# Row maxima turned whole, then split into two fp16 parts by VectorE, in a windowed-attention kernel

**Profiler page.** One profiled execution on the slowest core, in us unless ns is written; L12 is line 12 of the kernel. 1 busy time (PEld: TensorE's weight loads), 2 busy tenths in 40 slices (PEclk: granted clock), 3 DMA queues, 4 the chain that ended last, 5 costly groups with the idle time before them and its releaser, 6 DMA issues. The chain is left out here.

```text
span 6013.9 us, 112536 instructions
## 1 busy us (share of the span) xinstructions
PE 5506.1 (92%) x31662; PEld 2061.3 (34%) x31662; DVE 4564.8 (76%) x11509; ACT 3739.7 (62%) x8085; POOL 3681.0 (61%) x6550
## 2 busy tenths in 40 slices
PE   5999998987999998969999999969999989899998
PEld 3222333433223333442223324332233334344443
DVE  6888886557888885558888875478888865477776
ACT  5777776336777774356777773367777753355555
POOL 5777775126777772147777761167777741266666
PEclk7999999987999999979999999969999999888899
DMA  3111111122111111122111111121111111111111
GB/s 72 41 40 40 40 40 38 47 60 46 40 40 40 40 40 44 44 62 42 40 40 40 40 32 53 42 65 40 40 40 40 40 39 46 43 46 42 40 45 32
DMA packets 330230, 262.75 MB, mean 44 GB/s; under 512 B 89744, under 2 KB 288208, under 8 KB 329680
## 3 DMA queue, kind: packets, MB, share of 16 engines
q1 hardware_dynamic: 329680, 256.35, 18.6%
HBM read 69.39 MB, written 50.33 MB: 20 GB/s over the span
## 5 line engine op out<-in xcount | busy, mean ns | idle before, releaser
L1105 DVE TENSOR_REDUCE mx<-ps 128x1 f32<-128x512 f32 x4096 | 2543.4, 683 | 399.1 <-PE ps L643 389.1
L910 ACT ACTIVATE work<-ps 128x512 f32<-128x512 f32 x4096 | 2109.1, 601 | 400.3 <-PE ps L635 391.0
L643 PE MATMUL ps<-work 64*128 64x512 f16 x4096 | 1456.1, 389 | 70.3 <-DMA work<-parts 30.6
L635 PE MATMUL ps<-work 64*128 64x512 f16 x4096 | 1348.9, 380 | 0.0
L629 PE MATMUL ps<-work 64*128 64x512 f16 x4096 | 1275.6, 380 | 4.5 <-issue 4.2
L1405 POOL TENSOR_TENSOR cv_acc<-cv_acc,cv_tmp 128x192 f32<-128x192 f32 (+1 forms) x1792 | 1125.3, 628 | 0.0
L1399 POOL TENSOR_SCALAR cv_tmp<-vT,cw 128x192 f32<-128x192 f32 (+1 forms) x2048 | 893.7, 440 | 319.7 <-POOL cv_acc L1405 319.7
L672 PE MATMUL ps<-work,vaug 128*20 128x512 f32 x8192 | 1080.7, 600 | 1.7 <-ACT work L910 1.7
L973 ACT ACTIVATE work<-ps,cols 128x512 f32<-128x512 f32 x512 | 351.8, 687 | 759.4 <-PE ps L762 755.8
L1314 POOL TENSOR_TENSOR lnr<-mv,konst 128x4 f32<-128x4 f32 (+1 forms) x224 | 45.5, 203 | 1038.1 <-DVE mv L1055 1038.1
L643 PEld LDWEIGHTS ps<-work 64*128 64x128 f16 x4096 | 381.0, 94 | 694.5 <-DVE mx L1105 449.3
(11 more groups left out here) (131 smaller groups left out, 7126.7 us busy)
## 6 DMA issues: line engine op xcount, KB each, us to landing
work<-parts SPq DMA_DIRECT2D x4096, 32.0 KB, 2.0
work<-in_x SPq DMA_DIRECT2D x128, 128.0 KB, 2.7
xn_scratch<-work SPq DMA_DIRECT2D x128, 128.0 KB, 2.4
imgT<-xn_scratch SPq DMA_DIRECT2D x128, 128.0 KB, 2.8
imgT<-in_x SPq DMA_DIRECT2D x128, 128.0 KB, 2.7
x_scratch<-imgT SPq DMA_DIRECT2D x128, 128.0 KB, 2.3
att<-x_scratch SPq DMA_DIRECT2D x32, 512.0 KB, 4.3
out<-work SPq DMA_DIRECT2D x32, 512.0 KB, 3.5
```

What stands on the lines that cost most here:

```text
L635: pe.matmul(a_bank(n), units[rows, :], qmax[rows, t.T.q % 2, h, :], start=False, stop=True, tile_position=(HALF * odd, 0), skip_group_chec ...
L643: pe.matmul(v_bank(n), qcat[rows, win.q, mh, P * mi:P * mi + P], kcat[rows, win.q, mh, :], start=True, stop=True, tile_position=(HALF * od ...
L910: act.activation(probs[:, (U * t.nT + u) % PROBS, :], a_bank(n), ACT.Exp).then_inc(s_ae, 1)
L1105: dve.tensor_reduce(mx[:, win.q % 2, odd, 0, unit:unit + 1], v_bank(n), AX.X, ALU.max, negate=True) \
```

**Old kernel.**

- median of 3 runs: 6005.08 us (6004.24 to 6016.35)
- profiled execution: 6016.04 us, span 6013.9 us
- PE busy: 5506.1 us (92%)
- VectorE (DVE) busy: 4564.8 us (76%)
- ScalarE (ACT) busy: 3739.7 us (62%)
- GpSimd (POOL) busy: 3681.0 us (61%)
- 560 to 660 us, inside the attention stage: PE 96.78, DVE 88.93, ACT 75.65, POOL 76.93 of 100 us

**Computes.**

```python
qw = to_win(q) * scale            # windows x 4 heads x 512 tokens x 16
kw = to_win(k)
attn = jax.nn.softmax(jnp.einsum('whnd,whmd->whnm', qw, kw), axis=-1)
o = jnp.einsum('whnm,whmd->whnd', attn, vw) + lepe
```

**Patch.** Before, VectorE splits the 128x16 maxima on the partitions of the queries at the end of group 0 (a scaled fp16 copy, then the rest in f32); PE turns the 32 columns in group 1 into a corner of the V projection's bank in ScalarE's ring, and ScalarE copies the 32x128 rows, scaled, to fp16. After, PE turns the 16 unsplit columns in group 1 into a bank of VectorE's ring, which has its own place there behind the four maxima tiles of group 1; VectorE, at the end of its group 1, reads the 16x128 rows from PSUM twice and writes the two fp16 parts. ScalarE's copy is gone, and the V projection's bank is given back by the copy to `vT`.

```diff
-                if g == 1 and (t.L or t.R):
-                    if t.L:
-                        a["v", t.nL] = na
-                    if t.R:
-                        a["max_rows", t.nR] = na
+                if g == 1 and t.L:
+                    a["v", t.nL] = na
                     na += 1
+                if g == 1 and t.R:
+                    v["max_rows", t.nR] = nv
+                    nv += 1
...
-        mx = sb("mx", [P, 2, 2, 2, U // 2])
-        mxh = sb("mxh", [P, 2, U // 2], FP16)
-        mxb = sb("mxb", [2 * U, P], FP16)
+        mx = sb("mx", [P, 2, U])
+        mxr = sb("mxr", [U, 2, P], FP16)
...
-                            for odd in range(2):
-                                sp.dma_start(qmax[HALF * odd:HALF * odd + 2, t.R.q % 2, :, :],
-                                             mxb[U * odd:U * odd + U, :]).then_inc(s_mrow, DMA)
+                            for low in range(2):
+                                sp.dma_start(qmax[low:P:HALF, t.R.q % 2, :, :], mxr[:, low, :]).then_inc(s_mrow, DMA)
...
-                    if not t.R:
-                        mm.then_inc(s_af, 1)
+                    mm.then_inc(s_af, 1)
...
-                    pe.wait_ge(s_mxs, t.nR + 1)
-                    pe.transpose(a_bank(n)[0:2 * U, 3 * P:4 * P], mx[:, t.R.q % 2].rearrange("p a h i -> p (a h i)"),
-                                 ident[:, :]).then_inc(s_af, 1)
+                    n = v_no["max_rows", t.nR]
+                    pe.wait_ge(s_ve, v_free(n))
+                    pe.wait_ge(s_ve, v_emptied(v_no["max", t.nR, U - 1]))
+                    pe.transpose(v_bank(n)[0:U, 0:P], mx[:, t.R.q % 2, :], ident[:, :]).then_inc(s_vf, 1)
...
-                def store_max_rows(t):
-                    n = a_no["max_rows", t.nR]
-                    act.wait_ge(s_af, filled(n))
-                    act.wait_ge(s_mrow, 2 * DMA * t.nR + DMA)
-                    act.mul(mxb[:, :], a_bank(n)[0:2 * U, 3 * P:4 * P], 1 / MAXUNIT).then_inc(s_ae, 1)
...
                 def split_max(t):
-                    m = mx[:, t.R.q % 2]
-                    dve.wait_ge(s_ve, v_emptied(v_no["max", t.nR, U - 1]))
-                    dve.tensor_scalar(mxh[:, :, :], m[:, :, 0, :], 1 / MAXUNIT, None, ALU.mult).then_inc(s_mh, 1)
+                    n = v_no["max_rows", t.nR]
+                    rows = v_bank(n)[0:U, 0:P]
+                    dve.wait_ge(s_vf, filled(n))
+                    dve.wait_ge(s_mrow, 2 * DMA * t.nR + DMA)
+                    dve.tensor_scalar(mxr[:, 0, :], rows, 1 / MAXUNIT, None, ALU.mult).then_inc(s_mh, 1)
                     dve.wait_ge(s_mh, t.nR + 1)
-                    dve.scalar_tensor_tensor(out=m[:, :, 1, :], in0=mxh[:, :, :], scalar=-MAXUNIT, in1=m[:, :, 0, :],
-                                             op0=ALU.mult, op1=ALU.add).then_inc(s_mxs, 1)
+                    dve.scalar_tensor_tensor(out=mxr[:, 1, :], in0=rows, scalar=1 / MAXUNIT, in1=mxr[:, 0, :],
+                                             op0=ALU.mult, op1=ALU.subtract).then_inc(s_ve, 1)
...
-                        if g == 0 and t.R:
+                        if g == 1 and t.R:
                             split_max(t)
```

More of the change, by code:

```diff
@@ L309, in build @@
         s_dz, s_set, d_set = sem("zeros_set"), sem("constants_set"), sem("d_zeros_set")
-        s_ve, s_mh, s_mxs = sem("v_banks_emptied"), sem("max_high"), sem("max_split")
+        s_ve, s_mh = sem("v_banks_emptied"), sem("max_high")
         s_lo, s_rec = sem("low_part"), sem("recip_done")
@@ L490, in slot @@
                                 sp.wait_ge(s_kset, 2 * (b + 1))
-                            sp.wait_ge(s_ae, a_emptied(a_no["max_rows", t.nR]))
+                            sp.wait_ge(s_ve, v_emptied(v_no["max_rows", t.nR]))
                             if t.nR >= 2:
@@ L688, in project_v @@
                                        tile_position=(0, HB * a), skip_group_check=True)
-                    if not t.R:
-                        mm.then_inc(s_af, 1)
+                    mm.then_inc(s_af, 1)
                 def turn_max(t):
-                    n = a_no["max_rows", t.nR]
-                    if not t.L:
-                        pe.wait_ge(s_ae, a_free(n))
-                    pe.wait_ge(s_mxs, t.nR + 1)
-                    pe.transpose(a_bank(n)[0:2 * U, 3 * P:4 * P], mx[:, t.R.q % 2].rearrange("p a h i -> p (a h i)"),
-                                 ident[:, :]).then_inc(s_af, 1)
+                    n = v_no["max_rows", t.nR]
+                    pe.wait_ge(s_ve, v_free(n))
+                    pe.wait_ge(s_ve, v_emptied(v_no["max", t.nR, U - 1]))
+                    pe.transpose(v_bank(n)[0:U, 0:P], mx[:, t.R.q % 2, :], ident[:, :]).then_inc(s_vf, 1)
                 def turn_v(t):
@@ L929, in store_v @@
                         act.copy(grid(v_own[:, :], t.L), grid(a_bank(n)[:, 0:VH], t.L)[:, :, 1:65])
-                    a = act.copy(vT[:, :], a_bank(n)[:, 0:VH])
-                    if not t.R:
-                        a.then_inc(s_ae, 1)
-                def store_max_rows(t):
-                    n = a_no["max_rows", t.nR]
-                    act.wait_ge(s_af, filled(n))
-                    act.wait_ge(s_mrow, 2 * DMA * t.nR + DMA)
-                    act.mul(mxb[:, :], a_bank(n)[0:2 * U, 3 * P:4 * P], 1 / MAXUNIT).then_inc(s_ae, 1)
+                    act.copy(vT[:, :], a_bank(n)[:, 0:VH]).then_inc(s_ae, 1)
                 def store_v_by_key(t):
@@ L957, in slot @@
                             store_v(t)
-                        if g == 1 and t.R:
-                            store_max_rows(t)
                         if g == 3 and t.L:
@@ L1100, in tile_max @@
                     if unit == 0 and win.g >= 2:
-                        dve.wait_ge(s_af, filled(a_no["max_rows", win.g - 2]))
+                        dve.wait_ge(s_vf, filled(v_no["max_rows", win.g - 2]))
                     for place, odd in ((0, 1), (1, 0)):
@@ L1104, in tile_max @@
                         dve.wait_ge(s_vf, filled(n))
-                        dve.tensor_reduce(mx[:, win.q % 2, odd, 0, unit:unit + 1], v_bank(n), AX.X, ALU.max, negate=True) \
+                        dve.tensor_reduce(mx[:, win.q % 2, 2 * KC * odd + unit:2 * KC * odd + unit + 1], v_bank(n), AX.X, ALU.max, negate=True) \
                             .then_inc(s_ve, 1)
                 def split_max(t):
-                    m = mx[:, t.R.q % 2]
-                    dve.wait_ge(s_ve, v_emptied(v_no["max", t.nR, U - 1]))
-                    dve.tensor_scalar(mxh[:, :, :], m[:, :, 0, :], 1 / MAXUNIT, None, ALU.mult).then_inc(s_mh, 1)
+                    n = v_no["max_rows", t.nR]
[3 more added lines that the diff above has]
+                    dve.tensor_scalar(mxr[:, 0, :], rows, 1 / MAXUNIT, None, ALU.mult).then_inc(s_mh, 1)
                     dve.wait_ge(s_mh, t.nR + 1)
-                    dve.scalar_tensor_tensor(out=m[:, :, 1, :], in0=mxh[:, :, :], scalar=-MAXUNIT, in1=m[:, :, 0, :],
-                                             op0=ALU.mult, op1=ALU.add).then_inc(s_mxs, 1)
+                    dve.scalar_tensor_tensor(out=mxr[:, 1, :], in0=rows, scalar=1 / MAXUNIT, in1=mxr[:, 0, :],
+                                             op0=ALU.mult, op1=ALU.subtract).then_inc(s_ve, 1)
                 def normalise(t):
```

**After the run.** Slower: a run takes 0.7% more time than it did.

With the change the kernel took 6060.1 us (median of 5 runs, 6039.53 to 6063.35), against 6015.07 us (6004.24 to 6030.22, 5 runs) for the kernel before, timed beside it. The ratio is 1.007, with a 95% interval of 1.0045 to 1.0094: 45 us slower, and between 27 and 57 us by the interval.

What follows compares the result with a forecast made beforehand. The PE and VectorE chain in group 2 was taken to bound the slot: 0.4 us delay less up to 0.06, say 0.36 us in about 256 slots, is 92 us, so 6005 + 92 = 6097 us, between 6045 and 6125 us.

Steps and rivals of the forecast that it cites:

- What bounds the kernel there: Attention stage, group 2: PE and VectorE run as one chain; the output's turn waits 0.30 us for VectorE, in 244 slots.
- What the removals give: Removing the split ending group 0 gives at most 0.06 us a slot; removing ScalarE's 0.27 us copy gives nothing.
- Where the added work stands: Before group 2's maxima: VectorE sees the turned rows at about 572.9, with most of its 0.83 us idle already over.
- The step that failed: Two dependent VectorE instructions from PSUM take about 0.7 us, so group 2's maxima and the output's turn come 0.4 us later.
- The rival of the prediction: Two 16-partition reads fit in 0.3 us, group 2 starts as before, group 0 frees 15 us: 5990 us; faster: chance 0.06.

**Why the prediction was right in direction and twice too large in size.**

The main cause of the measured 45 us is this: VectorE's two split instructions begin only when TensorE has turned the maxima, at the end of group 1, and stand in program order ahead of group 2's maxima, so that these start 0.62 us after the group's first matmul instead of 0.43 us. When nothing was changed but TensorE's order, so that the rows were turned before the V projection and arrived while VectorE was still on group 1, the same work cost nothing: 6008.28 us, against 6013.92 us for the kernel before beside it, and 6060.1 us with the change as it was made.

Point by point:

- What bounds the kernel there. The prediction said that TensorE and VectorE run as one chain in group 2, tied at the output's turn, which waited 0.30 us for VectorE in 244 of 256 slots. It does so after the change too, 244 times, 0.30 us. This held.
- What the removals give. ScalarE's copy was put at nothing, and nothing came of it. The end of group 0 on VectorE was put at up to 0.06 us a slot; it was nothing, since VectorE's maxima of group 1 start 0.50 us after TensorE's first matmul with and without it. With one of the two split instructions left out, so that all the removals were in and no delay was left, the kernel took 6009.71 us against 6013.92 us for the kernel before; the interval of that ratio, 0.998 to 1.0005, has room for a gain of at most 12 us, and the 0.06 us a slot would have been 15 us.
- Where the added work stands. The turned maxima were expected to be done at the end of group 1, with most of VectorE's idle time already over. They were: VectorE idles 0.49 us before it sees them at 578.23 us and has about 0.33 us left until its first tile would be ready at 578.13 + 0.43 = 578.56 us. This held.
- The step that failed is the size of one term of the sum: the two dependent split instructions, with a small gap between them, were put at about 0.7 us. They occupy 0.52 us: 0.32 us from the first to the second, and 0.20 us from the second to the next maximum. Two things went into that. The rows of 128 partitions that served as the like took 340 and 343 ns, and these of 16 partitions took 278 and 279 ns; whether the partitions or the other operands make that difference, no run separates. And a duration was taken for a place in the queue: the second instruction lasts 278 ns, but the maximum behind it starts after 0.20 us. The Trainium skill (Vector Engine (DVE) Microarchitecture Reference, section 5.2 Measured stream behaviour on trn2) gives, for streams of 32-bit integers, about 1.04 ns for each column and about 75 ns for an instruction once the queue overlaps. That would be 208 ns for 128 columns, an estimate from that page; the trace agrees, with 0.20 us between the starts of the second split instruction and the maximum behind it, and 0.21 us between two first split instructions put one behind the other, on f32 rows from PSUM.
- How the miss doubled. The turned maxima were also seen 0.03 us after the turn, not 0.07 us. Only the part of the work that does not fit into the idle time counts, so about 0.2 us less of it halved the delay: 0.4 us were forecast and 0.19 us measured at VectorE's start. Of that, 0.18 us reach the slot that was read, and 0.16 us a slot the whole last image: 41 to 46 us in 256 slots, where 92 us were forecast. The measured median lay in the forecast range of 6045 to 6125 us with some luck: the kernel before took 6015.07 us beside it and not the 6005 us that the sum began with, from which the same 45 us would have given 6050 us.
- The rival of the prediction was that two reads of 16 partitions take no more than 0.3 us, so that group 2 starts as before. They take 0.52 us; a single one, which lasts 0.28 us, does fit, and then group 2 starts 0.43 us after its first matmul, as before.

One more instruction, put in front of the second split, gave the same result from the other side: it lasts 0.27 us in its row, 0.17 us a slot were paid for it, and the kernel took 6103.99 us, 44 us above the changed one.

**What to carry to other kernels.**

Idle time of an engine is of use to new work only from the moment at which that work's input exists: measure the gap from the producer's end to the next binding instruction, not the gap in the engine's own row. If the work does not fit, look first at whether the producer can run it earlier in its own order; here swapping two neighbours on TensorE removed the whole loss. It did not make the change a gain: 6008.28 us against 6013.92 us, with an interval of the ratio of 0.9978 to 1.0005, is the time of before. For short instructions in a queue, take the distance between starts from the trace rather than the duration of one.

**What the runs showed of the hardware that was not expected.**

The old split read its 16 columns from SBUF, and its first instruction took 175 to 690 ns. The new one reads 128 columns from PSUM and takes 277 to 280 ns in all 256 slots (ns as min/median/max, first and last start, form); first before, then after:

```profile
L1111 DVE TENSOR_SCALAR mxh<-mx x256: 175/666/690, 130.9 to 4883.4; 128x16 f16<-128x16 f32 x128
L1113 DVE SCALAR_TENSOR_TENSOR mx<-mxh,mx x256: 174/176/659, 131.1 to 4884.1; 128x16 f32<-128x16 f16 x128
```

```profile
L1098 DVE TENSOR_SCALAR mxr<-ps x256: 277/279/280, 135.0 to 4923.7; 16x128 f16<-16x128 f32 x128
L1100 DVE SCALAR_TENSOR_TENSOR mxr<-ps,mxr x256: 277/278/279, 135.3 to 4924.0; 16x128 f16<-16x128 f32 x128
```

In the kernel before, 255 of these 512 instructions took over 400 ns. Each of them started while a GpSimd instruction of L1405 was running, and ended 0.03 to 0.04 us after it. Two such pairs:

```profile
568.71 0.72 POOL L1405 TENSOR_TENSOR cv_acc<-cv_acc,cv_tmp 128x256 f32<-128x256 f32 x1
568.79 0.68 DVE L1111 TENSOR_SCALAR mxh<-mx 128x16 f16<-128x16 f32 x1
...
582.76 0.72 POOL L1405 TENSOR_TENSOR cv_acc<-cv_acc,cv_tmp 128x256 f32<-128x256 f32 x1
582.86 0.66 DVE L1113 SCALAR_TENSOR_TENSOR mx<-mxh,mx 128x16 f32<-128x16 f16 x1
```

568.71 + 0.72 = 569.43 and 568.79 + 0.68 = 569.47; 583.48 and 583.52 in the second pair. The Trainium skill (SBUF — State Buffer, section SBUF: two separate sides) says that VectorE and GpSimd share a pair of ports by an exclusive lock: a VectorE instruction in a 2-port mode, or with two SBUF inputs against a GpSimd instruction that reads SBUF, and the GpSimd instruction exclude each other, and the later of the two waits out the whole instruction of the earlier. These rows agree with that, though no run here isolated it: the second pair has the two SBUF inputs, and in which mode the first instruction of the split ran is not shown. In this kernel the half microsecond was free, since VectorE then waited for PE anyway.
